# A graph-attention layer in one core: where the slot products, the prefix product and one adjacency load stand in the start-up

## The chip, the cores and the metric

One core of a Trainium2 chip runs the whole program. The metric is the device time of one execution in microseconds (us), median over runs. The kernel has a fast path, which is all that runs here, and a general path behind a test at the end, which is not taken.

## The reference, cut to what matters

```python
# x, masked_x: (4096, 256) f32; adj: (4096, 4096) bool, about 0.05% ones plus the diagonal
lQ = masked_x @ Wlq;  lK = x @ Wlk;  lV = x @ Wlv + blv
gQ = masked_x @ Wgq;  gK = mean(x) @ Wgk;  gV = mean(x) @ Wgv + bgv
es = masked_x @ Wes;  eV = masked_x @ Wev + bev
local_scores = where(adj, lQ @ lK.T / 16, -1e9);  global_scores = gQ @ gK.T / 16
m = max(max(local_scores, 1), global_scores, es)
le, ge, ee = exp(local_scores - m), exp(global_scores - m), exp(es - m)
denom = sum(le, 1) + ge + ee
out = layernorm(x + maximum((le @ lV + ge * gV + ee * eV) / denom, masked_x))
```

Because the adjacency is so sparse, a tile of 128 rows needs only the columns that any of its rows names; the kernel finds them, gathers those rows of x and of the values, and works on at most 320 listed columns instead of 4096.

## The kernel before, in words

The 4096 rows are 32 tiles of 128. The adjacency comes in 16 pairs of tiles of 1 MB each (`load_pair`, line 227). DVE packs a pair into codes (`pack`, its first large operation is line 542), and for each group of 8 tiles (four pairs) it decodes the codes (`decode`, `compact`), makes list masks (`masks`, ends at line 630) and at last the list of row numbers `idx_all` (`select`, ends at line 654). In between PE makes two small things for the group: the prefix product over row counts (`starts`, lines 836 and 837), on whose result `masks` waits, and 24 slot products (`slots`, line 845), which wait for the masks and on which `select` waits.

The start-up does this for group 0 (pairs 0 to 3). Beside it PE transposes all of x (line 794) and multiplies it with the value weights in 16 steps of the value loop (`table_values`, line 804, four matmuls each; in f32 each is two instructions in the trace). ACT copies each step's result (line 398) and stores it (line 402, 16 stores of 256 KB) into `table`, a DRAM tensor whose rows hold x in the left half and values in the right. SP fills the left half with four copies of 1 MB (`x_in_table`, line 235). In this kernel the value loop stands still for `starts(0)` after step 12 and for `slots(0)` after step 14. After it PE folds the weights (lines 812 to 895), which needs nothing from the table.

POOL then gathers table rows, three indirect transfers a tile (`gather`, line 355). The first waits for `idx`, for all four `x_in_table` copies (`table_x`) and for all 16 value stores (`v_out`); `gather(2)` also waits until pair 5 has passed line 542 (`or1` at 6), since pair 5 lies in memory that the gathers of tiles 2 and 3 write. DVE packs pairs 4 and 5 ahead of the scores of tile 0, in this order.

The queue order on SP is the program's: x, pairs 0 to 3, weights, masks, `x_in_table(0)` and `(1)`, pair 4, `x_in_table(2)` and `(3)`, then a wait for `v_out`, pair 5, three tiles each of `x_own` and `m_row` (128 KB each), a wait for `gather(0)`, pairs 6 and 7.

The main loop runs over tiles. For each, PE transposes gathered rows (line 953), makes scores (917, 920), transposes the exponentials (908), multiplies with the values (937, 940) and prepares later tiles (821, 828, 966). DVE packs pairs 6 and 7 in its first two steps; the pack of pair 7 stands ahead of the epilogue of tile 0 (line 676 writes `acc`), for which PE's line 937 of tile 1 waits.

Of the kernel before, what the change touches and what calls it, by code (L numbers as in the profile page):

```python
# [58 lines left out]
def build(nc, x, adj, masked_x, Wlq, Wlk, Wlv, blv, Wgq, Wgk, Wgv, bgv, Wes, Wev, bev, out):  # L59
    ctx = ExitStack()  # L60
    with ctx:
# [3 lines left out]
        def sem(name):  # L65
            return ctx.enter_context(nc.semaphore(name))
# [122 lines left out]
        def s(name):  # L189
            if name not in S_:  # L190
                S_[name] = sem("s_" + name)
            return S_[name]
# [7 lines left out]
        def adj_slot(p):  # L200

            home = [0, 1, 2, 0, 1, 2] + [q % 2 for q in range(6, PAIRS)]
            return home[p], home[:p].count(home[p])

        def adj_earlier(p):

            home = [0, 1, 2, 0, 1, 2] + [q % 2 for q in range(6, PAIRS)]
            same = [q for q in range(p) if home[q] == home[p]]
            return same[-1] if same else None
# [12 lines left out]
        def _(sp):  # L222
            def load_pair(p):
                b, _ = adj_slot(p)
                if adj_earlier(p) is not None:
                    sp.wait_ge(s("or1"), adj_earlier(p) + 1)
                sp.dma_start(adj_b[b], adj[bass.ts(p, 2 * P), :].rearrange("(j p) n -> p j n", p=P)).then_inc(s(f"adj{b}"), 16)
# [5 lines left out]
            def x_in_table(i):  # L233
                a = slice(i * N // 4, (i + 1) * N // 4)
                sp.dma_start(table[a, 0:D], x[a, :]).then_inc(s("table_x"), 16)
# [35 lines left out]
                mask_in(t)  # L271
            x_in_table(0)
            x_in_table(1)
            load_pair(4)
            x_in_table(2)
            x_in_table(3)

            sp.wait_ge(s("v_out"), 16 * HALVES)
            load_pair(5)
            for t in range(3):  # L280
                own_in(t)
# [503 lines left out]
        def _(pe):  # L785
            t_ = nc.tensor

            def transposed_x(q):
                pe.wait_ge(s(f"x{piece_of(q)}"), 16)
                for h in range(H):  # L790
                    if q >= 2:
                        pe.wait_ge(s("xtc"), 2 * (q - 2) + h + 1)
                    for c in range(4):
                        last = t_.transpose(bank[x_bank(q, h)][:, c * P:(c + 1) * P], held[:, 4 * q + c, h * P:(h + 1) * P], ident[:, :])
                    last.then_inc(s("xtp"), 1)

            def table_values(i):
                pe.wait_ge(s("xtc"), 2 * (i // 2) + 2)
                if i >= 2:
                    pe.wait_ge(s("vc"), i - 1)  # L800
                for j in range(2):
                    t = 2 * i + j
                    for h in range(H):
                        last = t_.matmul(bank[4 + i % 2][:, j * D:(j + 1) * D], xT_all[:, h, t * P:(t + 1) * P], wlv[:, h, :],  # L804
                                         start=(h == 0), stop=(h == H - 1))
                last.then_inc(s("vp"), 1)
# [25 lines left out]
            def starts(g):  # L832
                pe.wait_ge(s("counts"), g + 1)
                if g == 0:
                    pe.wait_ge(s("const"), 7)
                t_.matmul(bank[7][:, 0:G], before[:, :], n_row[:, :], start=True, stop=True)
                t_.matmul(bank[7][:, G:2 * G], ones[:, :], n_row[:, :], start=True, stop=True).then_inc(s("offs"), 1)

            def slots(g):
                pe.wait_ge(s("R"), g + 1)  # L840
                pe.wait_ge(s("masks"), g + 1)
                for t in range(G):
                    for c in range(LC):
                        o = (t * LC + c) * 20
                        last = t_.matmul(bank[7][0:FILL[c], o:o + SLOTS + 2],  # L845
                                         mask_list[g % 2][:, t, c * P:c * P + FILL[c]],
                                         R[:, t, :], start=True, stop=True)
                last.then_inc(s("G"), 1)
# [5 lines left out]
            for i in range(HALVES):  # L854
                if i % 2 == 0 and i // 2 + 2 < QUADS:
                    transposed_x(i // 2 + 2)
                table_values(i)
                if i == 12:
                    starts(0)
                if i == 14:  # L860
                    slots(0)
            for i in range(12, 16):
                if i == 12:
                    pe.wait_ge(s("xtc"), 2 * QUADS)
# [306 lines left out]
```

## Time and profile before

| | |
|---|---|
| median of 3 runs | 291.4 us (290.9 to 291.67) |
| profiled execution | 291.91 us, span 290.1 us |
| busy share of the span | PE 90%, DVE 69%, ACT 59%, POOL 54% |
| mean granted TensorE clock | 0.966 of full speed |
| HBM traffic | 56.69 MB read, 12.58 MB written |

Times of rows are counted from the span's start. The 1.8 us between span and time lie outside the program's first and last instruction. In the rows PEld is PE's weight load, "q" behind an engine's name is its sequencer, which issues transfers. A transfer's landing time counts from the start of its issue.

### The profile page before, as it was taken

The page shows a single profiled execution, that of the slowest core. Times are in us where ns is not written, and L with a number is a line of the kernel's source. Part 1 is how long each engine was busy: PE and PEld are TensorE (multiplying, and loading weights), DVE is VectorE, ACT ScalarE, POOL GpSimd, SP SyncE. Part 2 cuts the span into 40 slices and gives each one's busy share as a digit, 9 for nine tenths or more (in the row PEclk, how much of TensorE's full clock was granted, in tenths as well). Part 3 has the DMA queues.
Part 4 walks back from the last instruction along what each step waited for, and adds up shares of the span by engine and source line. Part 5 has one row for each costly group of instructions (what it writes and reads, how often), then busy time and mean ns, then how long its engine had stood idle before and what let it go on. Part 6 is the DMA issues. An engine that isn't in the chain of part 4 may idle for free. (4 is left out here: it accounts for less than half of the span.)

```text
span 290.1 us, 5620 instructions
## 1 busy us (share of the span) xinstructions
PE 261.1 (90%) x1592; PEld 224.8 (77%) x1592; DVE 200.5 (69%) x710; ACT 171.3 (59%) x480; POOL 156.5 (54%) x207
## 2 busy tenths in 40 slices
PE   2799998847999999998999999879999999999970
PEld 2788886727878888777888888768888888888840
DVE  0464985531789776879998769699987566546675
ACT  2446531552557765666677555847775786788651
POOL 7000000067257665887876478757774878887310
PEclk9999998975999999999999999999999999999995
DMA  7999999898948964389887646974554566455211
GB/s 234 393 361 400 371 334 393 305 330 242 342 119 280 303 192 145 115 265 317 273 303 217 145 128 178 303 246 141 169 168 124 157 204 199 150 156 184 62 38 36
DMA packets 44150, 65.45 MB, mean 226 GB/s; under 512 B 8533, under 2 KB 34904, under 8 KB 44120
## 3 DMA queue, kind: packets, MB, share of 16 engines
q1 hardware_dynamic: 32840, 39.66, 41.6%
q0 software_dynamic: 6656, 20.98, 24.2%
q10 hardware_dynamic: 4624, 4.46, 4.4%
q8 instruction: 13, 0.21, 0.3%
q14 instruction: 17, 0.14, 0.1%
HBM read 56.69 MB, written 12.58 MB: 239 GB/s over the span
## 5 line engine op out<-in xcount | busy, mean ns | idle before, releaser
L355 POOL DMA_INDIRECT vals<-table,idx_all x96 | 106.9, 1114 | 99.3 <-issue 83.6
L940 PE MATMUL bank<-vals,PT 128*128 128x256 f32 x192 | 46.9, 380 | 0.6 <-ACT PT L480 0.6
L664 DVE CUSTOM_DVE_ANT_0 SE<-bank,bias 128x448 f32<-128x448 f32 x32 | 19.9, 622 | 39.5 <-issue 38.3
L920 PE MATMUL bank<-xTl,TT 128*128 128x320 f32 x128 | 40.4, 438 | 2.0 <-ACT xTl L521 2.0
L940 PEld LDWEIGHTS bank<-vals,PT 128*128 128x128 f32 x192 | 35.7, 190 | 5.5 <-ACT PT L480 0.8
L513 ACT ACTIVATE o_t<-y,shift,rstd 128x256 f32<-128x256 f32 x31 | 18.6, 599 | 34.4 <-POOL shift L368 32.0
L828 PE MATMUL bank<-mT,A 128*128 128x128 f32 x256 | 34.8, 280 | 0.6 <-ACT mT L412 0.6
L966 PE MATMUL bank<-wevx,mT 128*128 128x259 f32 x128 | 34.2, 390 | 0.0
L828 PEld LDWEIGHTS bank<-mT,A 128*128 128x128 f32 x256 | 32.0, 196 | 0.8 <-ACT gKT L458 0.8
L953 PE MATMUL bank<-ident,vals 128*128 128x128 f32 x192 | 26.9, 277 | 5.7 <-DMA vals<-table,idx_all 5.7
L804 PE MATMUL bank<-wlv,xT_all 128*128 128x256 f32 x128 | 31.3, 401 | 0.0
L953 PEld LDWEIGHTS bank<-ident,vals 128*128 128x128 f32 x192 | 23.4, 143 | 9.0 <-DMA vals<-table,idx_all 6.0
L521 ACT COPY xTl<-bank 128x320 f32<-128x320 f32 x64 | 23.6, 416 | 8.7 <-PE bank L953 8.7
L920 PEld LDWEIGHTS bank<-xTl,TT 128*128 128x128 f32 x128 | 22.0, 192 | 8.0 <-ACT xTl L521 3.0
L804 PEld LDWEIGHTS bank<-wlv,xT_all 128*128 128x128 f32 x128 | 25.2, 202 | 3.4
L503 ACT ACTIVATE SE<-SE,negm_all 128x450 f32<-128x450 f32 x32 | 21.5, 672 | 5.6 <-DVE negm_all L668 5.6
L366 POOL TENSOR_TENSOR rstd<-ve,power 128x1 f32<-128x1 f32 x30 | 23.3, 776 | 2.5
L480 ACT COPY PT<-bank 128x512 f32<-128x512 f32 (+1 forms) x32 | 17.7, 554 | 10.7 <-PE bank L908 10.5
L966 PEld LDWEIGHTS bank<-wevx,mT 128*128 128x128 f32 x128 | 22.5, 196 | 1.9
L398 ACT COPY held<-bank 128x512 f32<-128x512 f32 x16 | 9.4, 586 | 20.5 <-PE bank L804 20.5
L497 ACT ACTIVATE squares<-y,ysum 128x256 f32<-128x256 f32 x32 | 16.4, 511 | 8.1 <-DVE ysum L699 8.1
L917 PE MATMUL bank<-xT_all,TT 128*128 128x128 f32 x128 | 20.0, 280 | 0.0
(143 smaller groups left out, 467.6 us busy)
## 6 DMA issues: line engine op xcount, KB each, us to landing
adj_area<-in_adj SPq DMA_DIRECT2D x14, 1024.0 KB, 8.2
table<-held ACTq DMA_DIRECT2D x16, 256.0 KB, 7.2
m_row<-in_L_gnn_masked_x SPq DMA_DIRECT2D x32, 128.0 KB, 4.1
table<-in_x SPq DMA_DIRECT2D x4, 1024.0 KB, 13.3
x_own<-in_x SPq DMA_DIRECT2D x32, 128.0 KB, 3.6
out_rows<-o_t SPq DMA_DIRECT2D x32, 128.0 KB, 1.8
held<-in_x SPq DMA_DIRECT2D x2, 1024.0 KB, 10.6
vals<-in_adj SPq DMA_DIRECT2D x2, 1024.0 KB, 9.9
```

The source lines that it names most:

```text
L355: g_.indirect_dma_start(out=into, out_offset=None, in_=table, in_offset=bass.IndirectOffsetOnAxis(ap=idx_all[0:FILL[c], t, c:c + 1], axis= ...
L366: g_.tensor_tensor(rstd[b][:, :], ve[b][:, :], power[:, :], ALU.pow).then_inc(s("pw"), 1)
L503: a_.activation(SE[t % 3][:, 0:DEN], SE[t % 3][:, 0:DEN], ACT.Exp, scale=-1.0, bias=negm_all[:, t, :], accum_out=SE[t % 3][:, DEN:DEN + 1] ...
L521: a_.copy(xTl[t % 2][:, h, :], bank[h][:, 0:LISTED]).then_inc(s("xl"), 1)
L664: v_.tensor_tensor_reduce(out=Et[:, 0:KEYS], in0=bank[2][:, 0:KEYS], in1=bias[t % 3][:, 0:KEYS], scale=1.0, scalar=3.0e38, op0=ALU.add, op ...
L804: last = t_.matmul(bank[4 + i % 2][:, j * D:(j + 1) * D], xT_all[:, h, t * P:(t + 1) * P], wlv[:, h, :], start=(h == 0), stop=(h == H - 1))
L828: last = t_.matmul(bank[6][:, o * P:(o + 1) * P], A[:, h, o * P:(o + 1) * P], mT[t % 3][:, h, :], start=(h == 0), stop=(h == H - 1))
L917: t_.matmul(bank[2][:, 0:P], TT[t % 3][:, h * P:(h + 1) * P], xT_all[:, h, bass.ts(t, P)], start=(h == 0), stop=(h == H - 1))
L920: last = t_.matmul(bank[2][:, P:KEYS], TT[t % 3][:, h * P:(h + 1) * P], xTl[t % 2][:, h, :], start=(h == 0), stop=(h == H - 1))
L940: last = t_.matmul(bank[4][:, 0:D], PT[n % 2][:, c + 1, :], v, start=(n >= ALONE and c == 0), stop=(c == LC - 1))
L953: last = t_.transpose(bank[h][:, c * P:(c + 1) * P], rows_in, ident[:, :])
L966: last = t_.matmul(bank[5][:, 0:D + 3], mT[t % 3][:, h, :], wevx[:, h, :], start=(h == 0), stop=(h == H - 1))
```

## The change

Three calls move. On PE, `starts(0)` is called after value step 13 instead of 12, and `slots(0)` after the whole value loop instead of after step 14. On SP, `load_pair(4)` is issued after the wait for the value stores instead of between the second and the third `x_in_table`. Nothing is added or taken out.

```diff
             x_in_table(0)
             x_in_table(1)
-            load_pair(4)
             x_in_table(2)
             x_in_table(3)
 
             sp.wait_ge(s("v_out"), 16 * HALVES)
+            load_pair(4)
             load_pair(5)
             for t in range(3):
                 own_in(t)
...
                 table_values(i)
-                if i == 12:
+                if i == 13:
                     starts(0)
-                if i == 14:
-                    slots(0)
+            slots(0)
             for i in range(12, 16):
                 if i == 12:
                     pe.wait_ge(s("xtc"), 2 * QUADS)
```

On PE, at the end of the value loop (L804), before the change; the rows x12 and x8 hold three and two steps of four matmuls:

```order
L804 MATMUL bank<-wlv,xT_all 128x256 x12
L836 MATMUL bank<-n_row,before 128x8
L837 MATMUL bank<-n_row,ones 128x8
L804 MATMUL bank<-wlv,xT_all 128x256 x8
L845 MATMUL bank<-R,mask_list 128x18 x2
L845 MATMUL bank<-R,mask_list 64x18
...
L804 MATMUL bank<-wlv,xT_all 128x256 x4
L812 MATMUL bank<-ident,SE 128x128 x12
```

The same place on PE in the changed kernel:

```order
L804 MATMUL bank<-wlv,xT_all 128x256 x16
L836 MATMUL bank<-n_row,before 128x8
L837 MATMUL bank<-n_row,ones 128x8
L804 MATMUL bank<-wlv,xT_all 128x256 x8
L845 MATMUL bank<-R,mask_list 128x18 x2
L845 MATMUL bank<-R,mask_list 64x18
...
L812 MATMUL bank<-ident,SE 128x128 x12
```

One value step went ahead of the prefix products, and the last one went ahead of the slot products, so the weights' transposes (L812) now follow those directly.

On SP's queue, around the wait for the value stores (`s_v_out`), where `adj_area` is pair 4 and `vals` is pair 5:

```order
 L245 DMA mask_own<-in_adj 128x128 x8
-L235 DMA table<-in_x 1024x256 x2
-L227 DMA adj_area<-in_adj 128x2x4096 [waits s_or1]
-L235 DMA table<-in_x 1024x256 x2
-L227 DMA vals<-in_adj 128x2x4096 [waits s_or1,s_v_out]
+L235 DMA table<-in_x 1024x256 x4
+L227 DMA adj_area<-in_adj 128x2x4096 [waits s_or1,s_v_out]
+L227 DMA vals<-in_adj 128x2x4096 [waits s_or1]
 L250 DMA x_own<-in_x 128x256 x3
 L240 DMA m_row<-in_L_gnn_masked_x 128x256 x3
```

The four table copies now follow one another, and two adjacency pairs instead of one stand behind the wait, ahead of the same six small loads.

## Rows read from the trace of the kernel before

**Rows 1.** Windows: us, busy time by engine, PEclk, DMA share, GB/s.

```profile
61.10:66.80 5.70, 0.00 (x0) 0.00 (x0) 4.04 (x10) 2.23 (x10) 4.48 (x5) 0.61 1.01 347
66.80:72.60 5.80, 5.78 (x23) 5.40 (x24) 0.00 (x0) 1.60 (x4) 4.51 (x5) 0.50 0.89 244
72.60:276.20 203.60, 198.33 (x1277) 171.91 (x1276) 154.78 (x546) 137.22 (x390) 139.70 (x173) 1.00 0.65 199
```

**Rows 2.** Timeline of PE: start, length, line, operation, idle before and releaser.

```profile
40.65 0.39 PE L836 MATMUL bank<-n_row,before 128*128 128x8 f32 x2
...
41.12 3.70 PE L804 MATMUL bank<-wlv,xT_all 128*128 128x256 f32 x16
45.81 2.21 PE L845 MATMUL bank<-R,mask_list 128*128 128x18 f16 x24 [0.99 <-DVE mask_list L630]
47.95 3.07 PE L804 MATMUL bank<-wlv,xT_all 128*128 128x256 f32 x8
...
66.82 1.54 PE L953 MATMUL bank<-ident,vals 128*128 128x128 f32 x6 [5.74 <-DMA vals<-table,idx_all]
...
80.23 0.82 PE L953 MATMUL bank<-ident,vals 128*128 128x128 f32 x6
...
85.66 0.67 PE L937 MATMUL bank<-held,PT 128*128 128x256 f32 x2 [0.66 <-DVE acc L676]
```

**Rows 3.** Timeline of DVE in the start-up: idx, packs of pairs 5 and 7.

```profile
50.27 0.18 DVE L654 TENSOR_SCALAR idx_all<-keyg 128x24 uint32<-128x24 f32 x1
...
62.45 0.13 DVE L538 MEMSET vals<- 128x32 uint32 x2 [7.24 <-DMA vals<-in_adj]
62.61 1.23 DVE L542 SCALAR_TENSOR_TENSOR work<-vals 128x1024 uint32<-128x1024 uint32 x1
...
65.91 0.87 DVE L562 MAX8 top<-code 128x8 f32<-128x128 f32 x4
...
80.75 0.12 DVE L538 MEMSET adj_area<- 128x32 uint32 x2 [0.78 <-DMA adj_area<-in_adj]
```

**Rows 4.** Timeline of SP's queue: start and length of issues.

```profile
38.34 1.54 SPq L227 DMA_DIRECT2D adj_area<-in_adj  x1
...
57.48 0.38 SPq L227 DMA_DIRECT2D vals<-in_adj  x1
...
66.79 0.89 SPq L227 DMA_DIRECT2D adj_area<-in_adj  x2
```

**Rows 5.** Timeline of POOL: the first instruction of gather 0 and of gather 2.

```profile
59.18 1.30 POOL L355 DMA_INDIRECT vals<-table,idx_all  x1 [53.07 <-issue]
...
67.60 1.02 POOL L355 DMA_INDIRECT vals<-table,idx_all  x1 [0.30 <-issue]
```

**Rows 6.** Timeline of ACT's queue: the last value store.

```profile
51.67 0.37 ACTq L402 DMA_DIRECT2D table<-held  x1
```

**Rows 7.** Issues of windows 41.06:42, 51.5:52, 57.4:57.6: KB each, us to landing.

```profile
table<-in_x SPq DMA_DIRECT2D x1, 1024.0 KB, 17.0
...
table<-held ACTq DMA_DIRECT2D x1, 256.0 KB, 5.8
...
vals<-in_adj SPq DMA_DIRECT2D x1, 1024.0 KB, 4.9
```

**Rows 8.** DMA of window 52:55: all packets.

```profile
DMA packets 1130, 1.14 MB, mean 379 GB/s; under 512 B 19, under 2 KB 1130, under 8 KB 1130
```

**Rows 9.** DMA of window 60.5:63: its only queue, SP's (packets, MB, share of 16 engines).

```profile
q1 hardware_dynamic: 636, 0.98, 104.2%
```

**Rows 10.** DMA of windows 68:73 and 73:80.7: POOL's queue (q0) and SP's (q1).

```profile
q1 hardware_dynamic: 289, 1.13, 77.9%
q0 software_dynamic: 62, 0.17, 14.2%
...
q0 software_dynamic: 393, 1.24, 50.4%
q1 hardware_dynamic: 592, 1.18, 46.6%
```

## The prediction, made before the result was known

> **What bounds the kernel now.** I read the windows first, then PE's timeline, then the queues of SP and POOL. From 72.6 to 276.2 us PE is busy 198.3 of 203.6 us at the full clock, 2.4 GHz [rows 1]: the main loop is PE's, and only what lets it start sooner, or fills one of its few holes, moves the end. The one large hole is ahead of it. From 61.1 to 66.8 us PE does nothing, its clock falls to its lower level, and it runs the first 5.8 us after it at half clock [rows 1]. The hole ends with the landing of the last transfer of `gather(0)`, at 66.82 [rows 2]. So the change is worth what it does to that landing, and after it to two waits that are close: PE turns to the rows of tile 2 at 80.23 and waits 0.66 us at 85.66 for `acc`, which stands behind the pack of pair 7, itself 0.78 us late for its load [rows 2, 3].
>
> What holds `gather(0)`? POOL begins it at 59.18, and the row blames nothing by name [rows 5]. Its list was ready at 50.27 + 0.18 = 50.45 [rows 3], so it is one of the two table waits. The last value store is issued at 51.67 and lands 5.8 us later, at 57.5 [rows 6, 7]; SP, which waits for it alone, goes on at 57.48 [rows 4]. The last x copy is issued just after 41.06 and takes 17.0 us, to 58.1 [rows 7]. The x copy is the later one, by 0.6 us, and POOL starts 1.1 us after it. Both are late because the transfer engines are full: 1.14 MB in 3 us of window 52:55, while the x copies drain [rows 8].
>
> **The change part by part.**
>
> *PE.* A value step costs 3.70 / 2 = 1.85 us [rows 2]. With one more of them ahead, the prefix products move from 40.65 to 42.5, the masks and so the slot products from 45.81 to 47.7, and `idx` from 50.45 to 52.3. The cover is the table: POOL can't begin before it is full, at 55.3 by the sum below, so the 1.85 us cost nothing; without that cover they would be the cost. In return the last step no longer waits for masks and slots. Steps 13 to 15 and the prefix products end at 40.65 + 0.47 + 3.70 + 1.85 = 46.7 instead of 47.95 + 3.07 = 51.0, and the last store is issued 4.3 us earlier, at 47.3. The weights' products start about 1 us earlier, at 49.9, and end in the same hole before 66.8: nothing.
>
> *Pair 4 leaves the queue ahead of the table.* It was issued at 38.34, ahead of two of the four x copies [rows 4]. Its 1.05 MB at 379 GB/s are 2.77 us [rows 8]. The engines are full from the copies on, so the last copy lands at 58.1 - 2.8 = 55.3. The last store, issued at 47.3 with 5.8 us to land, is there at 53.1; stores beside more traffic are slower, and from both sides I bound it by 53.1 and 55.3. I take 54.9. POOL starts at 59.18 - 2.8 = 56.4.
>
> *Pair 4 joins the queue behind it.* Now 2.1 MB instead of 1.05 MB, and then the same six small loads, stand on SP's queue when the gather begins. This is the price that no row shows directly. From 60.5 to 63 the engines move 0.98 MB and every packet is SP's, although POOL had started its first transfer at 59.18 [rows 5, 9]. At that rate, 0.39 MB a us, one more pair is 2.7 us. If the gather's packets wait until SP's are nearly through, as they do here, `gather(0)` lands at 66.8 - 2.8 + 2.7 = 66.7. If they don't wait, it lands 66.82 - 59.18 = 7.6 us after its start as before, at 64.0. If two pairs hold it back longer than one does, it lands later: from 68 to 73, with pairs 6 and 7 just issued, POOL's queue gets 0.17 MB and SP's 1.13 [rows 10]. The bounds are thus 64.0 and about 67.6. The nearest row is that of the same place with one pair, so I take 66.7: minus 0.1 us.
>
> *DVE.* Pair 5 took 4.9 us to land [rows 7]. Pair 4, issued at 54.9, lands at 59.8, its pack takes as long as that of pair 5, 65.91 + 0.87 - 62.45 = 4.3 us, to 64.1, and pair 5, down by 62.5, passes line 542 at 64.1 + 0.2 + 1.2 = 65.5 [rows 3]. `gather(2)`, which started at 67.60 [rows 5], would be reached by POOL at 64.8 and so starts at 65.5, 2.1 us sooner. DVE is free again at 68.4, and the scores of tile 0 are not there before 72.6, since DVE now has nothing to do from 66.8 until then [rows 1]: no cost.
>
> *What the sooner gathers give.* Gathers 1 to 3 no longer run all beside pairs 6 and 7. Pair 7 is landed 80.75 - 66.79 = 14.0 us after the two were issued [rows 3, 4], beside 1.24 + 0.17 MB of gathers [rows 10]. POOL's 2.1 us lead is some 0.4 MB at 1.24 MB in 7.7 us, hence about 1 us off the landing of pair 7, more than the 0.66 us that PE waits at 85.66. I count 0.6 for that wait.
>
> The sum against the profiled execution: 291.91 - 0.1 - 0.6 = 291.2. That execution is 0.5 us above the median of 291.4; the same difference gives **290.7 us**.
>
> **The rivals.**
>
> *Fair sharing: faster by 2 us or more.* If the gather's packets take turns with SP's from their arrival, the extra pair ahead doesn't count, `gather(0)` lands at 64.0, and PE starts 2.8 us earlier, part of it at half clock. Were all of that at half clock and the rise no earlier, 1.4 us would be left, so 1.4 to 2.8 plus the 0.6 above: 288.0 to 289.4, middle 288.7. For it speaks 73 to 80.7, where the queues get 1.24 and 1.18 MB [rows 10]; against it, 60.5 to 63 and 68 to 73 [rows 9, 10]. The Trainium skill has this as a rule (DMA: Bandwidth & Descriptors, section Queues, rings and completion order): each transfer engine goes round the queues that have work, a packet at a time. By that rule the whole 2.8 us would be kept; the trace agrees in one of its stretches and not in the other two.
>
> *Starved gathers: slower.* If pair 5 behind pair 4 is as slow as pair 7 behind pair 6, 14.0 us from the first issue, it lands at 68.9, line 542 is passed at 70.3, and `gather(2)` starts 2.7 us later than now. PE turned to its rows at 80.23. It did not wait there, so between nothing and all of the 2.7 us shows up as a new wait, by how much of the time from 67.60 to 80.23 the transfers now need beside pairs 6 and 7; that crowd is slow [rows 10], so I take two thirds, 1.8 us: 293.2. It decides from the point where pair 5 lands after 66.8, since line 542 is then passed after 68.2. Against it: pair 7 was slow beside four gathers' traffic, and only `gather(0)` and `gather(1)` can run beside pair 5.
>
> *Nothing is moved.* The bytes ahead of `gather(0)` and of pair 7 are the same in sum; if the sooner gathers only push pair 7 back, the time stays at 291.4.
>
> **How the numbers follow.** About 0.3% (0.9 us) is what a measurement of this kernel can tell from no change. My forecast has 0.50, with its own range of 289.9 to 291.5: 0.22 of it faster, 0.26 the same, 0.02 slower. Fair sharing 0.21, all faster. Starved gathers 0.17, all slower. Nothing moved 0.12: 0.11 the same, 0.01 slower. That is 0.43 faster, 0.37 the same, 0.20 slower. The range leaves out the better half of fair sharing and the worse half of the starved case: 288.8 to 292.8.
>
> **What the changed profile would show.** The last store issued near 47.3; the last x copy landed near 55.3 and the first gather at 56.4; `idx` near 52.3, ahead of it; PE's hole ending at 66.7, with POOL's queue empty in the stretch in which pairs 4 and 5 move; `gather(2)` at 65.5; the wait for `acc` near 85 gone. A hole that ends near 64 means fair sharing. A hole of PE ahead of the rows of tile 2 near 80 means starved gathers. I am wrong in the base if the first gather doesn't begin near 56.4: then the table wasn't held back by pair 4's bytes.

## The result, and the profile after

| | before | changed |
|---|---|---|
| median of 14 runs each | 292.22 us (290.01 to 294.71) | 290.22 us (288.7 to 292.93) |
| ratio, 95% interval | | 0.9949 (0.9926 to 0.9971) |
| profiled execution | 291.91 us, span 290.1 us | 288.7 us, span 287.0 us |

The kernel became faster by half a per cent: 1.5 us by the ratio, 0.8 to 2.2 by its interval. The ratios, here and below, leave out runs more than 1.5 per cent above their kernel's fastest. The profiled execution of the changed kernel is the fastest of its 14, so the 3.2 us between the two profiles are more than the change gives; a second profile of it (below) is 289.79 us. The lines of the changed file from 858 on are one lower: 952 is 953 before, 936 is 937. In the kernels of the experiments that have added lines they move on by these.

Windows of the changed kernel (columns as in [rows 1], the engines being PE, PEld, DVE, ACT and POOL): PE's hole, the stretch at low clock after it, the main loop.

```profile
59.50:66.20 6.70, 0.00 (x0) 0.00 (x0) 5.26 (x13) 2.22 (x10) 4.76 (x5) 0.54 1.05 363
66.20:70.30 4.10, 4.08 (x17) 3.90 (x18) 2.77 (x8) 1.22 (x3) 2.55 (x3) 0.50 0.99 302
70.30:273.00 202.70, 198.87 (x1283) 172.59 (x1282) 154.44 (x545) 137.41 (x391) 142.54 (x175) 1.00 0.66 201
```

The hole ends 0.6 us sooner, at 66.2, and only 4.1 us at 1.2 GHz follow it, against 5.8 [rows 1].

PE's timeline of the changed kernel, for [rows 2]:

```profile
42.18 3.70 PE L804 MATMUL bank<-wlv,xT_all 128*128 128x256 f32 x16
46.87 2.21 PE L845 MATMUL bank<-R,mask_list 128*128 128x18 f16 x24 [0.99 <-DVE mask_list L630]
...
66.22 1.54 PE L952 MATMUL bank<-ident,vals 128*128 128x128 f32 x6 [6.74 <-DMA vals<-table,idx_all]
...
72.39 0.82 PE L952 MATMUL bank<-ident,vals 128*128 128x128 f32 x6
...
78.80 0.82 PE L952 MATMUL bank<-ident,vals 128*128 128x128 f32 x6
...
83.41 0.60 PE L936 MATMUL bank<-held,PT 128*128 128x256 f32 x2
```

The last row has lost its bracket: PE no longer waits for `acc`, and it starts this line 2.25 us sooner than in [rows 2].

DVE's timeline: `idx`, the packs of pairs 4, 5 and 7 (for [rows 3]).

```profile
51.33 0.18 DVE L654 TENSOR_SCALAR idx_all<-keyg 128x24 uint32<-128x24 f32 x1
60.62 0.13 DVE L538 MEMSET adj_area<- 128x32 uint32 x2 [9.12 <-DMA adj_area<-in_adj]
...
65.07 1.23 DVE L542 SCALAR_TENSOR_TENSOR work<-vals 128x1024 uint32<-128x1024 uint32 x1
...
78.42 0.12 DVE L538 MEMSET adj_area<- 128x32 uint32 x2
```

Pair 7's pack starts 2.3 us sooner and finds its load there.

SP's queue, POOL's timeline (the first and the last transfer of gathers 0 and 1, the first of gather 2) and ACT's last store, for [rows 4 to 6]:

```profile
53.92 0.39 SPq L227 DMA_DIRECT2D adj_area<-in_adj  x1
54.35 0.47 SPq L227 DMA_DIRECT2D vals<-in_adj  x1
...
66.19 0.89 SPq L227 DMA_DIRECT2D adj_area<-in_adj  x2
```

```profile
56.88 1.30 POOL L355 DMA_INDIRECT vals<-table,idx_all  x1 [50.77 <-issue]
...
64.53 0.95 POOL L355 DMA_INDIRECT vals<-table,idx_all  x1 [0.30 <-issue]
67.14 1.23 POOL L355 DMA_INDIRECT vals<-table,idx_all  x1 [1.66 <-DVE work L542]
```

```profile
46.53 0.37 ACTq L402 DMA_DIRECT2D table<-held  x1
```

POOL starts 2.3 us sooner than in [rows 5], and all of gather 1 is issued by 65.5, ahead of pairs 6 and 7 at 66.19. In the kernel before it was not. There POOL's row and the landing of this transfer are:

```profile
66.35 0.95 POOL L355 DMA_INDIRECT vals<-table,idx_all  x1 [0.30 <-issue]
```

```profile
vals<-table,idx_all POOLq DMA_INDIRECT x1, 6.7
```

It was still being issued at 66.79, when the two pairs went out, and landed at 73.0. PE wanted it 0.8 us after that.

The queues' shares in the changed kernel, windows 55:60.5 and 60.5:63, for [rows 9]:

```profile
q1 hardware_dynamic: 448, 1.71, 94.7%
...
q1 hardware_dynamic: 445, 0.69, 73.1%
q0 software_dynamic: 92, 0.31, 30.8%
```

POOL's queue (q0) moves nothing for 3.6 us after its first issue began at 56.88, as with one pair before; then it gets a third of the bytes, although pair 5 lands only at 64.2. Some 2 us of the 3.6 are the gather's own: one that starts at 108.40 in this trace, on idle engines, has its first bytes at 110.4.

### The profile page after: what moved, and what is told of

The parts are those of the page before. It is cut to its first block and busy times, and to the rows that moved or that the text cites. A ratio compares the mean times of both kernels' runs of the same rounds, so it can differ in the third digit from the quotient of the medians.

```text
span 287.0 us, 5620 instructions
## 1 busy us (share of the span) xinstructions
PE 258.4 (90%) x1592; PEld 223.3 (78%) x1592; DVE 200.2 (70%) x710; ACT 171.5 (60%) x480; POOL 158.4 (55%) x207
## 3 DMA queue, kind: packets, MB, share of 16 engines
q10 hardware_dynamic: 4624, 4.46, 4.5%
## 5 line engine op out<-in xcount | busy, mean ns | idle before, releaser
L355 POOL DMA_INDIRECT vals<-table,idx_all x96 | 108.0, 1125 | 96.0 <-issue 80.5
L804 PE MATMUL bank<-wlv,xT_all 128*128 128x256 f32 x128 | 29.0, 381 | 0.0
L804 PEld LDWEIGHTS bank<-wlv,xT_all 128*128 128x128 f32 x128 | 24.0, 193 | 2.9
L907 PE MATMUL bank<-ident,SE 128*128 128x128 f32 (+1 forms) x116 | 17.9, 272 | 0.6 <-ACT SE L503 0.6
```

Source lines behind the costliest of these rows:

```text
L355: g_.indirect_dma_start(out=into, out_offset=None, in_=table, in_offset=bass.IndirectOffsetOnAxis(ap=idx_all[0:FILL[c], t, c:c + 1], axis= ...
L907: last = t_.transpose(bank[3][0:k, c * P:(c + 1) * P], SE[n % 3][:, c * P:c * P + k], ident[:, :])
```

## The experiments

Twelve kernels were run, each against the kernel before on the same chip, and profiled once.

**Which of the moves counts.** The move on SP alone, with PE as before (`load_pair(4)` behind the wait for `v_out`, nothing else):

> Pair 4 behind the stores alone; PE as in the kernel before. Theory (bytes ahead of the table): the x copies are all landed by about 55.5 instead of 58.1; the last value store is still issued at 51.7 and lands by itself at about 56, so the first gather starts near 57, 2 us sooner than 59.2; PE's hole ends 0 to 1 us sooner; the ratio to the kernel before is 0.996 to 1.000. Rival (PE's order is what counts): without the earlier last store the gather starts no sooner than 59.0 and now has two pairs ahead of it, so PE's hole ends 2 us or more later and the ratio is 1.005 or above. Rival (the clock comes back sooner because PE's hole begins sooner): the hole begins at 61.1 as before, so the clock rises as late as before and the ratio is 1.000.

Measured: ratio 0.9951 (0.9931 to 0.9972), the same as all three moves. Its queue, POOL's first instruction and PE's restart:

```profile
56.02 0.38 SPq L227 DMA_DIRECT2D adj_area<-in_adj  x1
```

```profile
57.25 1.30 POOL L355 DMA_INDIRECT vals<-table,idx_all  x1 [51.14 <-issue]
```

```profile
66.10 1.54 PE L953 MATMUL bank<-ident,vals 128*128 128x128 f32 x6 [6.33 <-DMA vals<-table,idx_all]
```

The last store goes out late here, and SP passes the wait 2.1 us later than in the changed kernel, yet gather 0 lands at the same time and the gain is whole. The rival that PE's order counts has fallen. The clock rival is not tested here: it took the hole to begin at 61.1 as before, and the hole begins at 59.8 (66.10 less the wait of 6.33), for a reason that these rows don't show.

The two moves on PE alone:

```diff
-                if i == 12:
+                if i == 13:
                     starts(0)
-                if i == 14:
-                    slots(0)
+            slots(0)
```

> The two moves on PE alone; pair 4 stands between the x copies as in the kernel before. Theory (bytes ahead of the table): the last x copy still lands near 58, the first gather starts at 58.5 to 59.2, PE's hole ends within 0.7 us of 66.8, the ratio is 0.998 to 1.000. Rival (PE's order is what counts): the store that is 4.3 us sooner starts the gather 2 us sooner or more and the ratio is 0.995 or below. Rival (the clock): the hole begins 1 to 1.5 us sooner, the clock falls and rises 1 to 2 us sooner, and 0.5 to 1 us are won although the gather lands as before: ratio 0.997.

Measured: 0.9995 (0.9971 to 1.0019). PE's restart and its next wait, the two pairs on SP, and the last transfer of gather 1 on POOL:

```profile
65.86 1.54 PE L952 MATMUL bank<-ident,vals 128*128 128x128 f32 x6 [6.30 <-DMA vals<-table,idx_all]
...
73.76 0.87 PE L952 MATMUL bank<-ident,vals 128*128 128x128 f32 x6 [1.58 <-DMA vals<-table,idx_all]
```

```profile
65.83 0.89 SPq L227 DMA_DIRECT2D adj_area<-in_adj  x2
```

```profile
67.02 0.95 POOL L355 DMA_INDIRECT vals<-table,idx_all  x1 [0.30 <-issue]
```

This is the most telling trace. POOL begins only at 59.66, yet the hole ends as early as in the changed kernel, and the low clock lasts 4.0 us. PE then reaches gather 1 at 72.2 and stands for 1.58 us: the gather's last transfer was issued after the two pairs, and it lands at 73.7. What comes sooner at 66 is given back at 73. This speaks against the clock rival: the hole begins sooner (59.6) and the clock rises sooner, as it said, but the 0.997 that it wanted lies just outside the interval.

**How much of the profiled difference is the change.** The changed kernel once more, unaltered:

> The changed kernel unaltered, for a second profile. Theory: the hole ends near 66.2, the wait for acc near 83 is absent, the ratio is 0.993 to 0.997. If the profiled 3.1 us were the change's own size, the profile is again near 288.7; if part of it is where the clock rises after the hole, which the change does not set, the profile lies nearer to 290.2 and the rise stands at another distance from the hole's end than the 4.1 us seen.

Measured: 0.9948 (0.9921 to 0.9975), profiled at 289.79 us, span 288.1. A wait of 0.5 us for `xTl` near 117 is in almost every profile and serves as a mark:

```profile
65.95 1.54 PE L952 MATMUL bank<-ident,vals 128*128 128x128 f32 x6 [6.50 <-DMA vals<-table,idx_all]
117.13 1.34 PE L919 MATMUL bank<-xTl,TT 128*128 128x320 f32 x4 [0.51 <-ACT xTl L521]
```

The mark is at 117.16 in the first profile of the changed kernel, at 117.13 here, at 116.85 with pair 4 alone, at 119.49 in the kernel before and at 118.51 with PE's moves alone. So these profiles are 2.3 to 2.6 us sooner than the kernel before at the mark, and 1.4 to 1.7 us sooner than PE's moves alone: the gain is made ahead of it. Behind it the two profiles of one kernel differ by 1.1 us, which the change doesn't make. The rise of the clock was guessed wrongly: it stood 4.5 us behind the restart, near the first profile's 4.1.

**Whether gather 1 bounds the kernel before.** Matmuls without use were put into PE's hole, to keep its clock up: 12 in the kernel before, 13 in the changed one.

```diff
+                if n == -2:
+                    pe.wait_ge(s("idx"), 1)
+                    for _ in range(13):
+                        t_.matmul(bank[7][:, 0:D], ident[:, :], wlv[:, 0, :], start=True, stop=True)
                 if tile(n + 2):
```

The kernel before with them:

> The kernel before with 12 such matmuls in its hole. Theory (in the kernel before, the landing of gather 1 at 73 and of pair 7 at 80.7 stand directly behind PE, which is what the change removed): the clock stays up, but PE then waits for the rows of gather 1 near 71 to 73 and for acc near 85, and the ratio is 0.996 to 1.000. Rival (PE's low clock after the hole is what costs): the same 1.5 to 2.5 us are won as in the changed kernel, ratio 0.993 or below.

Measured: 1.0003 (0.9977 to 1.0029). A window from the restart on, and PE's waits:

```profile
67.40:74.00 6.60, 4.38 (x28) 3.67 (x28) 0.92 (x4) 2.63 (x7) 5.08 (x6) 1.00 0.89 259
```

```profile
67.44 0.87 PE L958 MATMUL bank<-ident,vals 128*128 128x128 f32 x6 [1.08 <-DMA vals<-table,idx_all]
...
74.18 0.87 PE L958 MATMUL bank<-ident,vals 128*128 128x128 f32 x6 [2.35 <-DMA vals<-table,idx_all]
...
76.15 1.93 PE L971 MATMUL bank<-wevx,mT 128*128 128x259 f32 x4
```

The clock is full up to 75, and all it buys is a wait of 2.35 us for gather 1. Behind this wait the clock is low again from 75.4 to 78.7: the four matmuls of line 971 take 1.93 us, and 1.04 at the full clock. So the matmuls don't bring PE to gather 1's rows sooner, but the ratio holds a second stretch at the low clock too and doesn't weigh gather 1 by itself. The changed kernel with the matmuls:

> The changed kernel with 13 matmuls (5.8 us, result unused) on PE inside the hole ahead of the first gathered rows, so that PE is not idle there. Theory (after the change nothing but PE's own pace and its low clock bounds the stretch from 66 to 80): the clock stays at the upper level, PE's first tiles run 1.5 to 2.5 us faster, and at least 1 us of it reaches the end: ratio to the kernel before 0.986 to 0.992. Rival (gathers 1 and 2 and pair 7 stand just behind PE also after the change): the time comes back as new waits for gathered rows near 71 and 77 or for acc near 81, and the ratio stays at 0.993 to 0.996.

Measured: 0.9900 (0.9869 to 0.9932).

```profile
66.50:72.60 6.10, 6.10 (x44) 5.54 (x45) 3.77 (x13) 2.70 (x8) 4.65 (x5) 1.00 0.88 341
```

```profile
66.50 0.87 PE L957 MATMUL bank<-ident,vals 128*128 128x128 f32 x6 [0.91 <-DMA vals<-table,idx_all]
77.72 0.88 PE L957 MATMUL bank<-ident,vals 128*128 128x128 f32 x6 [0.42 <-DMA vals<-table,idx_all]
```

Here PE runs through gather 1 without a wait and stops only at gather 2, for 0.42 us. The clock stays full from the hole on. The moves and the matmuls together win 1 per cent, of which 0.5 are the moves'; in the kernel before the matmuls win nothing. Gather 1's last transfer, issued at 64.11 ahead of the pairs, takes 5.0 us here and lands at 69.1.

**Whether gather 0 waits for SP's bytes.** In the changed kernel the six small loads were moved behind the wait for gather 0, ahead of pairs 6 and 7:

```diff
-            for t in range(3):
-                own_in(t)
-            for t in range(3, 6):
-                masked_in(t)
             sp.wait_ge(s("gath0"), 16 * LC)
+            for t in range(3):
+                own_in(t)
+            for t in range(3, 6):
+                masked_in(t)
             load_pair(6)
```

> The changed kernel with the six small loads (three of x_own, three of m_row, 0.79 MB) moved behind the wait for gather 0, ahead of pairs 6 and 7. Theory (the gather waits for what stands ahead of it on SP's queue): 0.79 MB at 0.39 MB a us are 2 us, so gather 0 lands at 64 to 65 instead of 66.2 and the end comes 1 to 2 us sooner than in the changed kernel, ratio to the kernel before 0.988 to 0.992. Rival (gathers and SP's loads share the engines in turn, or POOL's own pace sets the landing): gather 0 lands within 0.7 us of 66.2, and pairs 6 and 7, now behind the small loads, land 2 us later, so the ratio is 0.995 or more.

Measured: 1.0036 (1.0017 to 1.0056), slower than before. PE's waits, and DVE's for pair 6:

```profile
64.45 1.54 PE L952 MATMUL bank<-ident,vals 128*128 128x128 f32 x6 [3.60 <-DMA vals<-table,idx_all]
78.24 0.88 PE L952 MATMUL bank<-ident,vals 128*128 128x128 f32 x6 [0.96 <-DMA vals<-table,idx_all]
...
85.75 0.67 PE L936 MATMUL bank<-held,PT 128*128 128x256 f32 x2 [1.84 <-DVE acc L676]
```

```profile
75.54 0.13 DVE L538 MEMSET adj_area<- 128x32 uint32 x2 [3.81 <-DMA adj_area<-in_adj]
```

The theory's first half held: 0.79 MB less ahead, and gather 0 lands 1.8 us sooner. Its second half fell: the pairs behind the small loads are late, and PE waits for gather 2 and for `acc`. Five of the loads were then put behind the pairs instead (`m_row` of tile 3 stays ahead):

> The changed kernel with five of the six small loads (0.66 MB; m_row of tile 3 stays) behind pairs 6 and 7 instead of ahead of gather 0. Theory (gather 0 waits for SP's bytes, and the loss of the kernel with the small loads ahead of pairs 6 and 7 was these pairs being late): gather 0 lands near 64.6 and pairs 6 and 7 no later than in the changed kernel, so 0.5 to 1.5 us are won on it: ratio 0.990 to 0.994. Rival (what bounds is all bytes up to gather 2 and pair 7, whatever their order ahead of gather 0): pairs 6 and 7 reach the engines together with gathers 1 and 2, a wait for gather 2's rows comes up near 77 and the ratio is 0.995 to 1.000.

Measured: 0.9900 (0.9873 to 0.9927). PE's waits, the pairs' issue and the last transfer of gather 1 on POOL:

```profile
64.73 1.54 PE L953 MATMUL bank<-ident,vals 128*128 128x128 f32 x6 [6.55 <-DMA vals<-table,idx_all]
73.26 0.87 PE L953 MATMUL bank<-ident,vals 128*128 128x128 f32 x6 [2.59 <-DMA vals<-table,idx_all]
```

```profile
64.70 0.88 SPq L227 DMA_DIRECT2D adj_area<-in_adj  x2
```

```profile
65.10 1.30 POOL L356 DMA_INDIRECT vals<-table,idx_all  x1 [0.30 <-issue]
```

Gather 0 lands 1.5 us sooner than in the changed kernel and the ratio reads 0.005 better. But with the pairs out at 64.70, the last transfer of gather 1, which POOL starts at 65.10, comes behind them again, lands at 73.2, and PE waits 2.59 us for it. The mark stands at 118.01, behind the changed kernel's, and the profiled execution, 290.45 us, is slower than the median of 289.68: this trace doesn't show where the better ratio comes from.

**The prefix product's place.** `starts(0)` back behind step 12, the slot products behind the loop:

> The changed kernel with the prefix product back behind value step 12; the slot products stay behind the loop. Theory (the list is ready 4 us ahead of the table and the later prefix product is covered): idx near 50.4 instead of 51.5, everything from the first gather on as in the changed kernel, ratio 0.993 to 0.997. Rival (the prefix product's later place costs its 1.1 to 1.9 us): the ratio falls to 0.990 or below.

Measured: 0.9913 (0.9879 to 0.9947), from five runs; the profiled one is not among them, and its trace is not used. The interval overlaps that of the changed kernel, so a cost of the later place of up to 1 us isn't excluded by this run. The list's lead of 5.5 us over the first gather, 51.33 to 56.88 above, speaks against one.

**Four kernels that missed their aim.** Pairs 6 and 7 were to go out when POOL has issued gather 1 instead of when gather 0 has landed:

```diff
             gather(1)
+            pool.sem_inc(s("listed1"), 1)
...
-            sp.wait_ge(s("gath0"), 16 * LC)
+            sp.wait_ge(s("listed1"), 1)
             load_pair(6)
```

in the kernel before with 12 matmuls in the hole,

> The kernel before with the 12 matmuls in PE's hole, and with pairs 6 and 7 issued when POOL has issued gather 1 (about 67.3) instead of when gather 0 has landed (66.8). Theory (a transfer of gather 1 that is issued after pairs 6 and 7 lands near 73 to 74, and this is the wait that bounds the kernel before): gather 1 lands by 70.5, the 2.35 us wait near 74 of the kernel with the matmuls alone is gone or below 0.7, and 1 to 2 us are won: ratio 0.992 to 0.997. Rival (gather 1 is late because the transfer engines have too many bytes, in whatever order): it lands at 72.5 or later again and the ratio is 0.998 to 1.002.

in the kernel before alone,

> The kernel before with that other wait ahead of pairs 6 and 7 alone. Theory: gather 1 lands by 70.5; without the matmuls PE comes to it late in some executions and early in others, so 0 to 1 us are won, and the later pair 7 gives up to 0.5 us back: ratio 0.996 to 1.000. Rival (as above): 1.000 to 1.003.

in the kernel with five small loads behind the pairs,

> The kernel with five small loads behind pairs 6 and 7, whose pairs now wait until POOL has issued gather 1 (about 66) instead of for the landing of gather 0 (64.7). Theory: gather 0 still lands near 64.7, gather 1 now by 70 instead of 73.2, PE's wait of 2.59 us there goes, and 0.7 to 1.5 us are won on the kernel with the wait on gather 0: ratio 0.985 to 0.990. Rival (bytes in whatever order): a wait for gather 2 near 77 or for acc near 81 takes its place and the ratio stays at 0.990 to 0.994.

and in that one with 12 matmuls:

> The same with 12 matmuls in PE's hole: the clock stays up. Theory (PE then comes to gather 1, gather 2 and pair 7 some 2 us sooner than they can land): part of it is won, ratio 0.982 to 0.988, with a wait for gather 1 or 2 of up to 1.5 us in the trace. Rival (the landings already bound the kernel without the matmuls): ratio as that kernel's within 0.002.

Measured, in this order: 1.0049 (1.0016 to 1.0082), 1.0057 (1.0031 to 1.0084), 0.9972 (0.9943 to 1.0002), 0.9938 (0.9907 to 0.9969). None tests what was meant. SP's queue and PE's restart in the second:

```profile
62.02 0.89 SPq L227 DMA_DIRECT2D adj_area<-in_adj  x2
```

```profile
69.61 1.54 PE L954 MATMUL bank<-ident,vals 128*128 128x128 f32 x6 [7.88 <-DMA vals<-table,idx_all]
```

The increment came 5 us too early: the pairs were issued at 62.02, while POOL started the last transfer of gather 1 only at 67.06. What they do show is the price of SP's bytes once more. With two pairs beside gather 0 its landing goes from 66.8 to 69.6 us, of which 0.4 is POOL's later start, and the kernel is slower by 0.6 per cent. Gather 1's last transfer is again behind the pairs: in the first of the four it takes 8.1 us and PE, itself late, waits 0.32 us for it.

## Why the prediction was right, and where it was not

*Ahead of the gather: right.* Forecast were a last store at 47.3, the x copies landed at 55.3, the first gather at 56.4 and `idx` at 52.3, covered. Measured: 46.53, a gather at 56.88, `idx` at 51.33. That the bytes of pair 4 held the table back is shown by that move alone, which starts the gather at 57.25. The last x copy takes 15.5 us in the changed kernel, issued just after 40.2, and lands near 55.8. The store, for which the text counted 4.3 us, was worth nothing to the time: it lands 2.1 us later in that kernel, at no loss.

*The landing of gather 0: near, in part by luck.* Forecast 66.7, minus 0.1 us; measured 66.22 and 65.95 in two profiles, minus 0.6 and 0.9. The working counted from POOL's start and added the second pair. But the landing is much the same whatever the start and the pairs ahead: 65.86 with PE's moves alone (start 59.66, one pair), 66.10 with pair 4 alone (57.25, two pairs), 66.22 here (56.88, two pairs). That SP's bytes ahead count is shown by the small loads, worth 1.8 and 1.5 us; what makes these three alike is open. POOL's queue was to be empty in the stretch in which pairs 4 and 5 move; it was until 60.5, when pair 4 had landed, and then shared with pair 5.

*Fair sharing: fell.* It wanted 64.0. From 58.9, when the 2 us that a gather takes by itself were over, to 60.5 SP's 170 packets had the engines to themselves; from 60.5 to 63 both queues moved, POOL's with 92 packets and 0.31 MB, SP's with 445 and 0.69. The rule of the Trainium skill (DMA: Bandwidth & Descriptors, section Queues, rings and completion order), that a transfer engine goes round its queues packet by packet, agrees with the second stretch in that both move, though not one for one, and not with the first.

*Starved gathers: did not happen.* It was to decide from the point where pair 5 lands after 66.8; pair 5's pack began with its load there at 64.91, and PE did not wait at 78.80.

*What the sooner gathers give: mis-sized, and for a reason that was missed.* This term was counted at 0.6 us, and most of the 1.5 us arises behind the hole's end: PE's moves alone and the changed kernel measured beside them have holes that end at 65.86 and 65.95, and medians of 291.43 and 289.91 us. The forecast lead of `gather(2)`, 2.1 us, was 0.46 in the first profile (67.14 for 67.60), because pair 4's pack began at 60.62 and held pair 5's back. In the second profile it was 2.08 (65.52), and PE still came to the rows of tiles 1 and 2 within 0.03 us of the first: this lead was worth nothing. The lead that seems to have counted is that of gather 1. In four traces its last transfer is being issued, or still to be issued, when pairs 6 and 7 go out at the landing of gather 0: the kernel before, PE's moves alone, the kernel before with matmuls, the small loads behind the pairs. In all four it lands at 73.0 to 74.2, and in the three where PE is there by then, PE waits 1.58 to 2.59 us. In the changed kernel it is out first, and PE passes at 72.39 without a wait. The kernel before stood behind a wait that its own trace hardly shows, because PE came 0.8 us after the landing, slowed by its clock.

*The wait for `acc`: gone as forecast, but hardly for the reason given.* It was to go because POOL's lead takes gathers out of pair 7's way. PE's moves alone lose the wait too (line 936 starts at 84.77 without one), and there POOL starts 0.5 us later than in the kernel before. The two pairs take 10.7 us to land in the kernel before, by the median of the two, 8.6 in the changed kernel and 8.9 with PE's moves alone; why is open.

Left open is a clean test of gather 1 by itself: the four kernels built for it issued the pairs too early, so its role rests on the pattern of the traces and on the matmuls that pay in one kernel and not in the other, where the clock fell a second time. Against it stands the kernel with the small loads behind the pairs, which is not slower for its wait of 2.59 us. Also open is the split of the 1.5 us between the hole's end, the low clock and the wait for `acc`; in the first profile they are 0.6, some 0.9 (1.7 us less at half clock) and 0.66, together more than the ratio gives.

Two kernels read better than both: the changed kernel with the matmuls in the hole and with the five small loads behind the pairs, each at 0.990 of the kernel before. Their intervals touch that of the changed kernel, so that they are better than it is not shown.

## What to carry to other kernels

Ask of each gather what has been issued on the other queues just ahead of it: here one transfer that was still being issued when two 1 MB loads went out took 6.7 us to land, and 5.0 us where it went out ahead of them (the changed kernel with matmuls). A stage whose wait shows no idle time can still be the bound: look how long before its use each operand landed, as with gather 1's 0.8 us here, since the first edit that makes the engine faster will find it. Moving a load out from ahead of a bottleneck only pays if it doesn't come back ahead of the next one.

## What the runs showed of the hardware that was not expected

The semaphore increment that stands behind an indirect transfer in POOL's program was seen by SP at 62.02, 5 us before POOL started that transfer at 67.06; in the other three kernels with it the lead was 4.4 to 4.9 us. An indirect transfer that started on idle engines had its first bytes 2.0 us later (108.40 to 110.4). The stretch at the low TensorE clock after holes of 5.74, 6.74, 6.50 and 6.30 us lasted 5.8, 4.1, 4.5 and 4.0 us in four profiles that did the same work (the kernel before, the changed one twice, PE's moves alone). With 12 or 13 matmuls in the hole the clock was full when the gathered rows came; it fell again behind a wait of 2.35 us in one of the four kernels that had them and of 4.46 us in another (low from 68.3 to 71.7), and stayed full behind one of 3.51 us in a third.
